# Linear attention begun behind two of four chunks of the input, with the other two normed and turned inside its first steps

**Profile.** One profiled execution on the slowest core, in us unless ns is written; L12 is line 12 of the kernel. 1 busy time (PEld: TensorE's weight loads), 2 busy tenths in 40 slices (PEclk: granted clock), 3 DMA queues, 4 the chain that ended last, 5 costly groups with the idle time before them and its releaser, 6 DMA issues.

```text
span 1239.9 us, 32078 instructions
## 1 busy us (share of the span) xinstructions
PE 1142.7 (92%) x10554; PEld 937.9 (76%) x10554; DVE 979.5 (79%) x2499; ACT 768.2 (62%) x2314; POOL 570.4 (46%) x729
## 2 busy tenths in 40 slices
PE   3888887899999699999999999999999987999997
PEld 2556665899999567777777777777777766999996
DVE  6688887688888576887788787788887776788885
ACT  2555553232222199898889898889988894434432
POOL 2677775555555644454445444545544442111112
PEclk9999999899999799999999999999999999999999
DMA  8000000000000000000000000000000000000000
GB/s 281 18 2 0 0 1 2 1 1 1 0 0 1 1 1 2 2 2 1 2 2 0 0 0 0 0 0 0 0 0 1 1 1 2 8 10 13 9 12 19
DMA packets 14304, 12.32 MB, mean 10 GB/s; under 512 B 1779, under 2 KB 12565, under 8 KB 13973
## 3 DMA queue, kind: packets, MB, share of 16 engines
q1 hardware_dynamic: 14228, 11.34, 3.0%
HBM read 9.24 MB, written 2.10 MB: 9 GB/s over the span
## 4 chain that ended last, share of the span: by engine, by line
PE 72%; DVE 11%; issue 7%; POOL 5%; ACT 2%; DVEq 1%; POOLq 0%; ACTq 0%
PE bank L191 23%; PE bank L977 10%; PE bank L1042 10%; PE bank L1071 10%; PE bank L1084 5%; PE bank L840 4%; PE bank L1258 2%; POOL rstd L365 2%; DVE la_work L507 2%; DVE stat L298 2%; PE bank L560 1%; PE bank L552 1%; PE bank L795 1%; PE bank L383 1%; DVE mv L303 1%
## 5 line engine op out<-in xcount | busy, mean ns | idle before, releaser
L994 ACT ACTIVATE work<-bank,work 128x256 f32<-128x256 f32 x512 | 235.6, 473 | 59.9 <-DVE work L986 59.2
L986 DVE TENSOR_REDUCE work<-bank 128x2 f32<-128x512 f32 x256 | 164.0, 682 | 113.2 <-PE bank L977 113.2
L1008 POOL TENSOR_TENSOR work<-work 128x512 f32<-128x512 f32 x64 | 66.6, 1040 | 279.2 <-DVE work L1002 279.2
L960 POOL TENSOR_TENSOR work<-work 128x512 f32<-128x512 f32 x128 | 164.2, 1283 | 29.6 <-DVE work L952 15.6
L1014 ACT ACTIVATE work<-work 128x256 f32<-128x256 f32 x384 | 161.6, 509 | 0.0
L1042 PE MATMUL bank<-ident,work 128*128 128x128 f32 x1024 | 141.4, 278 | 4.9 <-DVE work L950 1.5
L1042 PEld LDWEIGHTS bank<-ident,work 128*128 128x128 f32 x1024 | 111.2, 141 | 38.2 <-issue 20.2
L1071 PE MATMUL bank<-work 128*64 128x256 f32 x1024 | 138.5, 392 | 0.5 <-DVE work L1057 0.5
L840 PE MATMUL bank<-WrT,moe_work 128*128 128x128 f32 x1024 | 137.9, 279 | 0.0
L977 PE MATMUL bank<-work 32*128 32x256 f32 x2048 | 130.4, 391 | 2.5 <-ACT work L994 1.6
L363 POOL TENSOR_SCALAR ve<-mv 128x2 f32<-128x2 f32 x128 | 28.8, 225 | 221.4 <-DVE mv L303 221.3
(11 more groups left out here) (176 smaller groups left out, 2868.3 us busy)
## 6 DMA issues: line engine op xcount, KB each, us to landing
X<-in_x SPq DMA_DIRECT2D x4, 512.0 KB, 6.0
wF<-in_L_ffn_h_w SPq DMA_DIRECT2D x2, 1024.0 KB, 9.8
out<-X SPq DMA_DIRECT2D x16, 128.0 KB, 1.8
w_qkv<-in_L_attn_w_qkv SPq DMA_DIRECT2D x1, 1536.0 KB, 9.1
WrT<-in_L_ffn_Wr SPq DMA_DIRECT2D x1, 1024.0 KB, 5.0
w_out<-in_L_attn_w_out SPq DMA_DIRECT2D x1, 512.0 KB, 10.4
wF<-in_L_ffn_w_w SPq DMA_DIRECT2D x2, 256.0 KB, 8.4
rope_sin<-in_rope_sin SPq DMA_DIRECT2D x1, 256.0 KB, 3.0
```

What stands on the lines that cost most here:

```text
L960: nc.gpsimd.tensor_tensor((QT if kind == "q" else KT)[:, p, a, :], rc[:, ru % 2, :], rs_[:, ru % 2, :], ALU.add).then_inc(c_rope, 1)
L986: nc.vector.tensor_reduce(nmax[:, QUAD * a + j, :], SB_[j][:, :].rearrange("p (t k) -> p t k", t=T), AX.X, ALU.max, negate=True).then_inc( ...
L994: ins = nc.scalar.activation(pr[:, a % 2, j, t, :], SB_[j][:, t * LEN:(t + 1) * LEN], ACT.Exp, bias=nmax[:, h, t:t + 1], accum_out=psum_[: ...
```

**Starting point.**

| | before |
|---|---|
| time, median of 3 executions | 1242.49 us (1240.1 to 1244.9) |
| profiled execution, its own time | 1241.68 us |
| its span | 1239.9 us |
| busy share PE, DVE, ACT, POOL | 92%, 79%, 62%, 46% |
| chain of waits that ended last | PE 72%, DVE 11%, issue 7%, POOL 5% |

**Reference program.**

```python
x = x + _layernorm(_L0_attn_ref(_layernorm(x), W_qkv, W_out))      # linear attention, 16 heads of 8
x = x + _layernorm(_L0_ffn_ref(_layernorm(x), ...))                # mixture of 16 experts, top 2
x = x + _layernorm(_L1_attn_ref(_layernorm(x), ...))               # softmax attention, 16 heads of 64
x = x + _layernorm(_L1_ffn_ref(_layernorm(x), ...))                # ternary feed-forward

def _layernorm(x, axis=-1, eps=1e-05):
    m = jnp.mean(x, axis=axis, keepdims=True)
    v = jnp.var(x, axis=axis, keepdims=True)
    return (x - m) / jnp.sqrt(v + eps)
```

```python
qkv = x @ W_qkv.T                       # q, k: elu + 1; v as it is
...
attn = jnp.einsum('bhld,bhmd->bhlm', qi, ki) * causal
num = jnp.einsum('bhlm,bhme->bhle', attn, vi) + jnp.einsum('bhld,bhde->bhle', qi, S)
den = attn.sum(-1) + jnp.einsum('bhld,bhd->bhl', qi, Z)
```

**Modification.** Linear attention begins behind chunks 0 and 1. Chunks 2 and 3 are normed and turned inside its steps 0 and 1: the statistics of chunk 2 behind the norming of chunk 1, its norming and the statistics and norming of chunk 3 in step 0 of VectorE; the turns, four tiles at a time through bank Y, two in step 0 and two in step 1. Their normed tiles go to xg, memory of a later stage, in place of the two buffers that the chunks shared. The weights of the linear attention are loaded behind chunk 1, ahead of the constants, and chunks 2 and 3 behind those.

```diff
+        EARLY_CHUNKS = 2
+        FIRST_TURNS = 2 * CHUNKS - EARLY_CHUNKS
+
+        def first_normed(c, k):
+            if c < EARLY_CHUNKS:
+                return zxn[:, c, k, :]
+            return xg[:, 2 * (c - EARLY_CHUNKS) + k // 4, k % 4 * P:(k % 4 + 1) * P]
+
         def first_apply_vector(dve, c):
             dve.wait_ge(z_rstd, c + 1)
-            if c >= 2:
-                dve.wait_ge(z_tp, c - 1)
             for k in range(CHUNK):
-                ins = nc.vector.tensor_scalar(zxn[:, c % 2, k, :], X[:, c * CHUNK + k, :],
+                ins = nc.vector.tensor_scalar(first_normed(c, k), X[:, c * CHUNK + k, :],
...
         def first_turn_tensor(pe, c):
             pe.wait_ge(z_xn, c + 1)
-            if c >= 2:
-                pe.wait_ge(z_xnT, c - 1)
             for k in range(CHUNK):
-                ins = nc.tensor.transpose(ZB[2 * (c % 2) + k // 4][:, k % 4 * P:(k % 4 + 1) * P],
-                                          zxn[:, c % 2, k, :], ident[:, :])
+                ins = nc.tensor.transpose(ZB[2 * c + k // 4][:, k % 4 * P:(k % 4 + 1) * P], first_normed(c, k), ident[:, :])
             ins.then_inc(z_tp, 1)
...
+        def late_turn_tensor(pe, c, half):
+            pe.wait_ge(z_xn, c + 1)
+            pe.wait_ge(z_xnT, EARLY_CHUNKS + 2 * (c - EARLY_CHUNKS) + half)
+            for k in range(4 * half, 4 * half + 4):
+                ins = nc.tensor.transpose(Y[:, k % 4 * P:(k % 4 + 1) * P], first_normed(c, k), ident[:, :])
+            ins.then_inc(z_tp, 1)
+
+        def late_turn_scalar(act, c, half):
+            act.wait_ge(z_tp, EARLY_CHUNKS + 2 * (c - EARLY_CHUNKS) + half + 1)
+            nc.scalar.activation(XnT[:, (2 * c + half) * BLK:(2 * c + half + 1) * BLK], Y[:, :], ACT.Copy)\
+                .then_inc(z_xnT, 1)
...
-            for c in range(CHUNKS):
+            def load_chunk(c):
                 part = slice(c * CHUNK, (c + 1) * CHUNK)
                 sp.dma_start(X[:, part, :], xv[:, part, :]).then_inc(s_x[c], 16)
-                if c == 0:
-                    sp.dma_start(ident[:, :], const["ident"]).then_inc(s_ident, 16)
+            load_chunk(0)
+            sp.dma_start(ident[:, :], const["ident"]).then_inc(s_ident, 16)
+            load_chunk(1)
+            sp.dma_start(la_qkv[:, :], w["L0_attn_W_qkv"]).then_inc(s_w[LA], 16)
+            sp.dma_start(la_out[:, :], w["L0_attn_W_out"]).then_inc(s_w[LA], 16)
             for name, dst in (("tri", tri), ("hm", hm), ("sm", sm), ("iota", iota),
                               ("own", own), ("rope_cos", rope_cos), ("rope_sin", rope_sin)):
                 sp.dma_start(dst[:], const[name]).then_inc(s_const, 16)
-            sp.dma_start(la_qkv[:, :], w["L0_attn_W_qkv"]).then_inc(s_w[LA], 16)
-            sp.dma_start(la_out[:, :], w["L0_attn_W_out"]).then_inc(s_w[LA], 16)
+            for c in range(EARLY_CHUNKS, CHUNKS):
+                load_chunk(c)
...
-            for c in range(CHUNKS):
+            for c in range(EARLY_CHUNKS):
                 first_rstd_pool(pool, c)
             pool.wait_ge(z_xnT, 1)
             pool_xT(pool, LA, 0, 0)
             pool_xT(pool, LA, 1, 1)
+            first_rstd_pool(pool, EARLY_CHUNKS)
             def la_step(i, p):
                 la_mask_pool(pool, i, 0)
...
                 if i_is(i, 0):
-                    pool.wait_ge(z_xnT, CHUNKS)
+                    first_rstd_pool(pool, EARLY_CHUNKS + 1)
+                if i_is(i, 2):
+                    pool.wait_ge(z_xnT, FIRST_TURNS)
...
-            first_stats_vector(dve, 0)
-            for c in range(CHUNKS):
-                if c < CHUNKS - 1:
-                    first_stats_vector(dve, c + 1)
+            for c in range(EARLY_CHUNKS):
+                first_stats_vector(dve, c)
+            for c in range(EARLY_CHUNKS):
                 first_apply_vector(dve, c)
+            first_stats_vector(dve, EARLY_CHUNKS)
...
                 if not i_is(i, 0):
                     la_state_vector(dve, i - 1)
                     la_divide_vector(dve, i - 1, 0)
+                if i_is(i, 0):
+                    first_apply_vector(dve, EARLY_CHUNKS)
...
                 if more:
                     la_feat_vector(dve, i + 1, 1 - p, 1)
+                if i_is(i, 0):
+                    first_stats_vector(dve, EARLY_CHUNKS + 1)
...
+                if i_is(i, 0):
+                    first_apply_vector(dve, EARLY_CHUNKS + 1)
...
-            for c in range(CHUNKS):
+            for c in range(EARLY_CHUNKS):
                 first_turn_scalar(act, c)
...
                 if not i_is(i, 0):
                     la_sums_scalar(act, i - 1, 1)
+                if i_is(i, 0, 1):
+                    late_turn_scalar(act, EARLY_CHUNKS + i, 0)
...
                 if not i_is(i, 0):
                     la_turn_scalar(act, i - 1)
+                if i_is(i, 0, 1):
+                    late_turn_scalar(act, EARLY_CHUNKS + i, 1)
...
-            for c in range(CHUNKS):
+            for c in range(EARLY_CHUNKS):
                 first_turn_tensor(pe, c)
-            pe.wait_ge(z_xnT, CHUNKS)
             pe.wait_ge(s_w[LA], 32)
             la_qk_tensor(pe, 0, 0)
             la_v_tensor(pe, 0, 0)
             la_qk_tensor(pe, 1, 1)
+            pe.wait_ge(z_xnT, EARLY_CHUNKS)
...
                 if not i_is(i, 0, 1):
                     la_out_tensor(pe, i - 2)
+                if i_is(i, 0, 1):
+                    late_turn_tensor(pe, EARLY_CHUNKS + i, 0)
...
                     la_turn_tensor(pe, i - 1)
+                if i_is(i, 0, 1):
+                    late_turn_tensor(pe, EARLY_CHUNKS + i, 1)
```

More of the change, by code:

```diff
@@ L658, in first_turn_scalar @@
             for k in range(2):
-                ins = nc.scalar.activation(XnT[:, (2 * c + k) * BLK:(2 * c + k + 1) * BLK],
-                                           ZB[2 * (c % 2) + k][:, :], ACT.Copy)
+                ins = nc.scalar.activation(XnT[:, (2 * c + k) * BLK:(2 * c + k + 1) * BLK], ZB[2 * c + k][:, :], ACT.Copy)
             ins.then_inc(z_xnT, 1)
+        def late_turn_tensor(pe, c, half):
[8 more added lines that the diff above has]
+                .then_inc(z_xnT, 1)
         LA_LAG, LA_TURN_LAG = 2, 3
```

**After the run.** The edit hardly moved the run time (-0.28%).

| | before | after |
|---|---|---|
| time, median of 13 executions | 1241.76 us (1240.1 to 1244.9) | 1238.4 us (1236.47 to 1240.61) |
| profiled execution, its own time | 1241.68 us | 1238.69 us |
| its span | 1239.9 us | 1236.8 us |

The ratio is 0.9972, with a 95% interval of 0.9963 to 0.998: 3.4 us less, of a forecast 6.0.

The account below looks back on a forecast made before the run. The prediction took the start to be bound by a serial chain of four chunks ahead of linear attention's first matmul. 9.8 us earlier less 3.8 on VectorE gave 6.0 less, from 1242.5 to 1236.7 us, between 1232.5 and 1240.5.

Parts of the forecast that it names:

- The head start: Start of linear attention: its first matmul waits for the turn of chunk 1 alone, starting near 16.2 us, 9.8 us earlier.
- It reaches the end: Steps 0 and 1: late turns and copies mostly fit into gaps; everything behind starts 6.0 us earlier, after VectorE's 3.8.
- The roots on GpSimd: Reciprocal roots for the late chunks on GpSimd: taken as hidden, except for some tenths of a us.
- What VectorE gives back: Step 0 on VectorE: two normings and one set of statistics, 6.5 us; about 2.75 hide, 3.8 push the chain back.

**Why the forecast had the direction right and the gain too large.**

The change made the kernel 3.4 us faster (1241.76 to 1238.4 us, ratio 0.9972, 0.9963 to 0.998), where 6.0 us were forecast. The time lies inside the stated range of 1232.5 to 1240.5 us, which was wide enough for a term that was 3 us too small. The main cause: the earlier start is worth 10.1 us, and the norming of the late chunks inside steps 0 and 1 gives most of it back, because VectorE norms there beside GpSimd, is held up by it, and by its delay lets TensorE fall to its lower clock. The profiled executions are compared by one mark, the start of the second half of GpSimd's splitting of the softmax attention's weights, in step 1: it stands at 48.99 us before the change and at 46.75 after, so there 2.2 us are left of the 10.1.

- **The head start, forecast 9.8 us because linear attention waits for chunk 1 alone: right.** Its first matmul moved from 25.97 to 15.85 us, 10.1 us. No load held it up; the weights' place in the queue was not tried by itself.
- **It reaches the end, as the late chunks' turns on TensorE and copies on ScalarE fit into gaps: right, but for about 1 us.** With the norming of chunks 2 and 3 left out (their statistics and their reciprocal roots on GpSimd too), the mark stood at 39.94 us, 9.05 us earlier than before, and the time was 8.3 us lower, ratio 0.9926 (0.9909 to 0.9942). So the turns, the copies and GpSimd's splitting leave the start most of its worth.
- **The roots on GpSimd, forecast hidden but for some tenths: right.** VectorE waited 0.34 us for the root of chunk 3. TensorE waited too, for a copy that stands behind this root in GpSimd's program (0.79 us), but it then had to wait longer still for VectorE (2.68 us).
- **What VectorE gives back, forecast 3.8 us: the step that failed.** The forecast took 2.11 us for each norming and 2.3 for the statistics, from the start of the kernel, and let 2.75 us of the sum hide in VectorE's idle times. Of these, 0.74 us (at 44.36 us before, ahead of the features of a later sequence) stood in step 1, behind all the moved work, and hid nothing: in the kernel after VectorE idles 2.56 us there. By the mark, the norming gave back 6.8 us (46.75 us in the kernel after, 39.94 with the norming left out). The runs split it:
  - 2.8 us are the norming, statistics and roots where no norming runs beside the weights' casts (42.70 against 39.94). That is less than the forecast.
  - 4.05 us come with the casts beside it (46.75 against 42.70). With GpSimd's casts put behind the norming of chunk 3 and nothing else changed, that norming took 3.17 us in place of 4.98, the features behind it started 1.9 us earlier, and the kernel took 1235.57 us, about twice the gain (ratio 0.9945, 0.9932 to 0.9959).
  - Of these 4.05 us, about 1.9 are VectorE's own delay and about 2.2 are the clock. In the kernel after TensorE idles 2.68 us behind the late VectorE, and its granted clock is 0.51 from 36 to 43 us; two groups of matmuls on the path, 1.06 and 1.08 us before, take 1.91 and 1.94. With that wait filled with 22 unused turns, VectorE just as late, the clock stayed at 1.00, the groups took 1.16 and 1.08 us and the mark stood 2.3 us earlier, 0.14 of them from ahead of this place.
- **The forecast saw neither**, because it priced the normings from the start of the kernel and looked at VectorE's idle times, but not at what the other engines do in the very microseconds into which the work moves. In the start GpSimd was busy beside a norming too, but with a root on 8 columns, and the eight tiles still took 2.11 us. In steps 0 and 1 it has masks and casts of 512 columns. The casts stood in the trace before, right behind the step's second mask (timelines of GpSimd and VectorE before):

```profile
14.54 1.66 POOL L644 TENSOR_TENSOR la_work<-la_work,nhalf 128x8 f32<-128x8 f32 x1
...
40.60 3.41 POOL L892 CAST w_hi<-w_qkv 128x512 fp32r<-128x512 f32 x6
...
41.73 1.89 DVE L507 TENSOR_TENSOR la_work<-bank,tri 128x512 f32<-128x512 f32 x3 [0.31 <-PE bank L498]
```

That VectorE is held up, and GpSimd is not, shows in the lengths: the six casts take 3.41 us in all three cases, before the change, beside the norming, and behind it. A norming of one tile goes from 0.27 us (2.13 for eight, alone) to about one cast's length, 0.57, beside the casts, and the one that was under way while a mask of 1.28 us ran took 1.39. The Trainium skill, "SBUF — State Buffer", section "Who interferes with whom", says that the two engines share a pair of ports, that `tensor_scalar` is among the instructions of VectorE that can enter a mode that uses it, and that in such a mode whoever is first has it for a whole instruction while the other fully blocks; the trace agrees for VectorE beside masks and casts, with the five normings that took 2.87 us beside the casts, 0.57 each. It does not show the rule for every instruction: beside the root, 1.66 us long, no norming was held up, and no row shows GpSimd waiting for VectorE. By the same section, a VectorE instruction with at most one input from SBUF, outside the modes that use both ports, is not held up; VectorE's own masks, which read PSUM and one tile of SBUF, agree: those at 41.73 us in the kernel before ran beside the same casts (40.60 to 44.01 us) and took 1.89 us for three, as elsewhere.

For the clock, the Trainium skill, "TensorE: Matmul & The Clock Gate", "Part 1: The HAM clock gate", says that "the default state is throttled, and activity releases the throttle"; the trace agrees, as the granted clock fell behind the 2.68 us of idle time and did not fall where unused turns stood in it. The length of one wait does not settle it alone: with the casts put behind the norming TensorE waited 2.25 us ahead of 31.23 us, and the clock stayed at 1.00.

What stays open: of the 1.05 us between the head start and what passes without the norming, the runs do not tell the late turns' share from that of the low clock in the twenties of microseconds, which shows in all these runs (0.63 to 0.69 from 20 to 25 us, from 25 to 30, or both). What the clock costs is shown at the mark; in the time, the run with the wait filled is 1.5 us below the kernel after by the medians (1236.89 against 1238.4), which is not clear of the noise.

**What to carry to other kernels.**

Work that is moved into another engine's busy stretch is not priced by what it took where that stretch was quiet: list what runs beside it on the engine that can hold it up, and put the two in order if one of them can wait (here one wait on GpSimd about doubled the gain, as its casts were not urgent). Then ask whom the delay leaves idle: here a TensorE that waited 2.7 us came back at half its clock, and VectorE's delay of 1.9 us cost 4.05. When two causes form a chain, mending the first mends the second, and their savings do not add.

**What the runs showed of the hardware that was not expected.**

- A norming of one tile by VectorE, SBUF to SBUF, takes 0.27 us alone and goes at GpSimd's pace, 0.57 us, beside a row of casts; the casts lose nothing (3.41 us for six, with and without it). Beside a mask of 1.28 us one tile took 1.39; beside a root on 8 columns, 1.66 us long, eight tiles took 2.11 and none was held up.
- The first two matmuls of the attention took 1.22 us before and 0.60 after, a factor of two, as between TensorE's two levels, 1.2 and 2.4 GHz. Before, TensorE had waited 2.2 and 2.3 us between the first three turns and 1.2 us ahead of these matmuls; after, it had worked since 12.15 us with a pause of 0.19. That alone does not explain it: in the four runs with the same start and the same pause (0.19 or 0.20 us) these two matmuls took 0.85, 0.85, 0.83 and 1.06 us, so the 0.60 belongs to that one execution. The column of the granted clock reads 1.00 in both stretches, so there the lengths of the instructions tell the level, and the column does not.
